# Two causal attention layers in one kernel: the value sums of full key tiles as two products of 256 queries, at two places of a step

### What does this kernel compute?

```python
scores = einsum('bhtd,bhsd->bhts', q, k) / sqrt(8)
scores = where(causal, scores, -inf)
probs  = softmax(scores, axis=-1)
attn   = einsum('bhts,bhsd->bhtd', probs, v)
x = layernorm(x + attn.transpose(0, 2, 1, 3).reshape(b, t, 128) @ Wo + bo)
```

### Which lines change?

`sums` gets a part number. For a full tile, part 0 multiplies queries 0 to 255 of each head and part 1 queries 256 to 511, each with four products; part 0 stands where the whole sums stood, ahead of score 2, and part 1 behind score 3, ahead of the next step's score 0. The semaphore that tells that the sums are done is raised by part 1. Sums of diagonal tiles stay whole, in the first place.

```diff
-            def sums(L, g, u, new):
+            def sums(L, g, u, new, part):
...
+                if part == 0:
...
+                        pe.wait_ge(s_exp, FILL[L, g, u, 3] + 1)
...
+                cols = slice(part * CH // 2, (part + 1) * CH // 2)
+                (tile, _, _), = tiles
+                for j in range(4):
+                    mm = pe.matmul(OT[32 * j:32 * j + 32, cols], Vq[:, tile, j, :], probs[:, u % SLOTS, j, cols],
+                                   start=(tile == 0 and part == 0), stop=False, skip_group_check=True)
+                if part:
+                    mm.then_inc(s_pv, 1)
...
                 scores(L, g, u, 0)
                 max_blocks(0)
                 scores(L, g, u, 1)
-                if u >= LAG:
-                    sums(L, g, u - LAG, new)
-                elif not new:
-                    sums(L, g - 1, NSTEP + u - LAG, False)
+                sums_before(0)
                 if u in rows_at and (more or not rows_at[u][0]):
                     max_rows(L, g + rows_at[u][0], rows_at[u][1])
                 scores(L, g, u, 2)
...
                 scores(L, g, u, 3)
+                sums_before(1)
```

More of the change, by code:

```diff
@@ L653, in scores @@
                 mm.then_inc(s_st, 1)
-            def sums(L, g, u, new):
+            def sums(L, g, u, new, part):
                 G = QUADS * L + g
                 c, tiles = STEPS[u]
[L659 to L662, removed]
-                if u in DIAG:
[L664 to L672, removed]
+                if part == 0:
+                    if u == STEP0[c]:
+                        if not (new and c == 0):
+                            pe.wait_ge(s_oe, NC * G + c)
+                        pe.wait_ge(s_vq, NC * G + c + 1)
+                    if u in DIAG:
+                        pe.wait_ge(s_tri, len(DIAG) * G + DIAG.index(u) + 1)
+                    else:
+                        pe.wait_ge(s_exp, FILL[L, g, u, 3] + 1)
+                if u in DIAG:
+                    if part == 0:
+                        for tile, t0, col in tiles:
+                            for j in range(4):
+                                mm = pe.matmul(OT[32 * j:32 * j + 32, t0:CH], Vq[:, tile, j, :],
+                                               probs[:, u % SLOTS, j, col:col + CH - t0], start=(tile == 0),
+                                               stop=(u in LAST and tile == tiles[-1][0]), skip_group_check=True)
+                        mm.then_inc(s_pv, 1)
+                    return
+                cols = slice(part * CH // 2, (part + 1) * CH // 2)
+                (tile, _, _), = tiles
+                for j in range(4):
+                    mm = pe.matmul(OT[32 * j:32 * j + 32, cols], Vq[:, tile, j, :], probs[:, u % SLOTS, j, cols],
+                                   start=(tile == 0 and part == 0), stop=False, skip_group_check=True)
+                if part:
+                    mm.then_inc(s_pv, 1)
@@ L687, in max_blocks, with sums_before @@
                             max_block(L, g + ahead, b)
+                def sums_before(part):
+                    if u >= LAG:
+                        sums(L, g, u - LAG, new, part)
+                    elif not new:
+                        sums(L, g - 1, NSTEP + u - LAG, False, part)
                 scores(L, g, u, 0)
@@ L718, in attention @@
                 for u in range(NSTEP - LAG, NSTEP):
-                    sums(L, QUADS - 1, u, False)
+                    for part in range(2):
+                        sums(L, QUADS - 1, u, False, part)
             def turn_sums(L, tile):
```

### Where does the old version spend its time?

One profiled execution on the slowest core, in us unless ns is written; L12 is line 12 of the kernel. 1 busy time (PEld: TensorE's weight loads), 2 busy tenths in 40 slices (PEclk: granted clock), 3 DMA queues, 4 the chain that ended last, 5 costly groups with the idle time before them and its releaser, 6 DMA issues.

```text
span 1113.5 us, 19845 instructions
## 1 busy us (share of the span) xinstructions
PE 981.2 (88%) x7264; PEld 374.9 (34%) x7264; DVE 782.8 (70%) x1078; ACT 697.4 (63%) x1368; POOL 166.5 (15%) x323
## 2 busy tenths in 40 slices
PE   6487889989999899895788899899989999999996
PEld 3222323232232324373222332323323233445544
DVE  5988899988888873347978889898899923301302
ACT  2144788877787878743346878778888877412210
POOL 6211102112110221312100121112102211000000
PEclk9558999999999999998659999999999989999998
DMA  6650101011010000007100010100100000000000
GB/s 207 219 202 1 38 17 30 16 31 37 2 44 24 16 1 1 1 30 233 45 2 23 22 38 16 31 23 16 45 16 23 2 1 1 0 1 1 19 1 19
DMA packets 38027, 41.55 MB, mean 37 GB/s; under 512 B 4272, under 2 KB 36272, under 8 KB 37808
## 3 DMA queue, kind: packets, MB, share of 16 engines
q1 hardware_dynamic: 36080, 32.72, 9.3%
q10 hardware_dynamic: 1856, 7.61, 1.9%
HBM read 26.29 MB, written 13.63 MB: 36 GB/s over the span
## 4 chain that ended last, share of the span: by engine, by line
PE 66%; DVE 22%; issue 6%; ACT 3%; DMA 1%; SPq 1%; POOL 0%; DVEq 0%; POOLq 0%; ACTq 0%
PE OT L669 21%; DVE maxp L1058 17%; PE ST L651 15%; PE ST L845 10%; PE MX L616 7%; PE MX L622 2%; PE MX L782 2%; PE MX L731 2%; ACT mrow L888 1%; PE ST L796 1%; ACT work L911 1%; PE ST L834 1%; PE ST L572 1%; PE ST L633 1%; DVE X L1102 1%
## 5 line engine op out<-in xcount | busy, mean ns | idle before, releaser
L911 ACT ACTIVATE work<-ST 128x512 f32<-128x512 f32 (+1 forms) x1152 | 577.4, 577 | 186.1 <-PE ST L651 182.4
L1058 DVE TENSOR_REDUCE maxp<-MX 128x2 f32<-128x1024 f32 (+2 forms) x576 | 640.1, 1161 | 75.0 <-PE MX L622 41.2
L669 PE MATMUL OT<-work,Vq 128*32 128x512 f32 (+3 forms) x2560 | 306.0, 561 | 1.9 <-POOL work L480 1.9
L616 PE MATMUL MX<-Kn,Qn 48*128 48x512 bf16 (+3 forms) x768 | 180.4, 377 | 57.6 <-DVE maxp L1058 50.1
L651 PE MATMUL ST<-Qn,Kn 51*128 51x512 bf16 (+3 forms) x768 | 212.2, 364 | 8.2 <-ACT mrow L888 3.7
L616 PE MATMUL MX<-Kr,Qr 48*128 48x512 bf16 (+3 forms) x512 | 122.9, 377 | 27.5 <-DVE maxp L1058 27.4
L651 PE MATMUL ST<-Qr,Kr 51*128 51x512 bf16 (+3 forms) x512 | 140.2, 363 | 3.7 <-ACT work L911 1.5
L651 PEld LDWEIGHTS ST<-Qn,Kn 51*128 51x128 bf16 x768 | 59.6, 98 | 160.6 <-ACT work L911 117.0
L845 PE MATMUL ST<-work,W 128*128 128x512 f32 x256 | 110.2, 592 | 0.0
L477 POOL TENSOR_TENSOR waited<-mhalf 128x4 f32<-128x4 f32 x96 | 19.0, 198 | 517.1 <-ACT work L911 517.1
L622 PE MATMUL MX<-tri 64*128 64x128 bf16 (+1 forms) x1024 | 88.6, 214 | 0.0
(11 more groups left out here) (103 smaller groups left out, 600.9 us busy)
## 6 DMA issues: line engine op xcount, KB each, us to landing
Kr<-k_all SPq DMA_DIRECT2D x64, 96.0 KB, 2.3
Qn<-q_all SPq DMA_DIRECT2D x48, 96.0 KB, 2.3
Kn<-k_all SPq DMA_DIRECT2D x48, 96.0 KB, 2.3
W<-pack ACTq DMA_DIRECT2D x1, 3658.0 KB, 14.3
q_all<-O SPq DMA_DIRECT2D x8, 384.0 KB, 2.6
k_all<-O SPq DMA_DIRECT2D x8, 384.0 KB, 3.3
q_all<-O SPq DMA_DIRECT2D x8, 256.0 KB, 3.0
k_all<-O SPq DMA_DIRECT2D x8, 256.0 KB, 3.3
```

Of the source, the lines that this page charges most:

```text
L616: mm = pe.matmul(dst[h], Q[rows, a, at + i * P:at + (i + 1) * P], K[rows, a, k * CH:k * CH + width], start=True, stop=k < c)
L669: mm = pe.matmul(OT[32 * j:32 * j + 32, t0:CH], Vq[:, tile, j, :], probs[:, u % SLOTS, j, col:col + CH - t0], start=(tile == 0), stop=(u i ...
L911: act.activation(probs[:, u % SLOTS, j, 0:WIDTH[u]], ST[:, fill % RING, 0:WIDTH[u]], ACT.Exp).then_inc(s_exp, 1)
L1058: dve.reduce_max(maxp[:, c % 2, heads, k].rearrange("p (a h) -> p h a", h=2), MX[:, 2 * (b % BUFS):2 * (b % BUFS) + 2, 0:pairs * width].re ...
```

### How fast was the old version?

| | us |
|---|---|
| median of 3 runs (1108.46 to 1115.69) | 1111.26 |
| profiled execution, own time | 1115.28 |
| profiled execution, span of its instructions | 1113.5 |
| TensorE busy | 981.2 (88%) |
| VectorE busy | 782.8 (70%) |
| ScalarE busy | 697.4 (63%) |

### Faster or slower?

New time over old: 0.972, so faster.

| | before | after |
|---|---|---|
| median | 1112.41 (4 runs, 1108.46 to 1115.69) | 1079.93 (4 runs, 1074.31 to 1086.16) |
| ratio | | 0.972, interval 0.968 to 0.976 |
| profiled execution, own time / span | 1115.28 / 1113.5 | 1083.81 / 1082.0 |
| mean granted clock of that execution | 0.938 | 0.944 |

The change is faster by 2.8%. The forecast of 1092.4 had the sign and the mechanism and was 12 us too slow; the median lies on the very edge of the range, which began at 1080.

A forecast was written before the change was run, and what follows sets the result against it. TensorE and VectorE wait for each other in a loop through the whole sums. Terms: -6.2 - 6.8 + 1.5 - 12.2 + 4.8 = -18.9 us, from 1111.26 to 1092.4; range 1080 to 1107, the forecast's own 1086 to 1099.

The forecast's parts named there:

- The loop: Middle-quad step: score 2, its exponential, score 1, whole sums, score 2 again, 2.39 us; halves would cut it.
- Steps 5 to 9: VectorE's gaps there close but for 0.45 at step 8: -1.03 us, counted 6 times, in second to last quads.
- Steps 12 to 18: Gaps close but for 0.9 at chunk 3's diagonal blocks; step 19's score 0 comes 0.85 us earlier, all 8 quads.
- Step 19: Waits for nothing, so it pays the split's extra TensorE work: +0.245 us, in 6 quads.
- The last quads: From step 19 on TensorE has nothing to wait for, so halves are paid in full: +2.4 us per layer.
- The other steps: Steps 0 to 4, 10, 11, 20 to 22 and 35 keep their order and shift whole.
- Steps 23 to 35: Laid as steps 21 to 35: gaps of 3.8 us, 1.65 left; -2.04 carried to the next quad, 6 times.
- First quads: Steps 0 to 13 of each layer's first quad: between -1.8 and +3.0 us for both layers, taken as 0.
- one dip: A dip of the granted clock within a quad costs 1.3 us; left in the range.
- The gaps did not move to the early block: Rival: VectorE starves before early blocks instead of late ones, only large gaps give something: 1109, chance 0.17.
- TensorE did not become the bound: Rival: edges and second weight loading make halves 0.65 us or more, nothing closes in middle quads: 1120, chance 0.09.
- The third rival: Half of the gaps left at masked blocks close too, 1.5 us per quad, 6 times: 1083, chance 0.12.

The follow-up runs named there:

- experiment 2: Changed kernel, but both half sums stand together in the first place, where the whole sums stood: 1117.57, ratio 1.004 to the kernel before.
- experiment 3: Changed kernel, but full tiles' sums are whole and all in the second place, behind score 3: 1103.67, ratio 0.993 to the kernel before.
- experiment 1: Changed kernel, but sums are whole again from step 19 on in each layer's last quad: 1076.22, ratio 0.969 to the kernel before.
- Experiment 5: Changed kernel, but sums whole at step 19 of every quad and from step 19 on in last quads: 1073.25, ratio 0.967.
- experiment 4: Changed kernel, but steps 0 to 13 of each layer's first quad keep whole sums: 1081.65, ratio 0.976 to the kernel before.
- experiment 8: Changed kernel, but halves only at steps 23 to 34 of each layer's first three quads, whole sums elsewhere: 1099.86, ratio 0.990.
- the second measurement: The changed kernel measured again with no edit: 1083.02 against 1110.21 for the kernel before, ratio 0.973.

### Why was the prediction right, and where not?

**The loop was right.** Half sums hold TensorE 0.57, as the earlier trace rows had them; a full step takes 2.22 to 2.24, at and just under the 2.24 to 2.28 forecast; a middle quad takes 88.74 (about 89.4); VectorE's idle time in it fell by 3.3 (forecast 3.7), and its busy time by another 1.1, as fed reductions overlap; and experiments 2 and 3 each bring back 2.39 to 2.40 by giving up one part of the change, the second place or the cut. The loop of the prediction, 0.43 + 0.60 + 0.05 + 0.31 + 1.00, holds for whole sums at either place.

**The terms that held.** Steps 5 to 9: -1.02, forecast -1.03. Steps 12 to 18: -0.92, forecast -0.85. Step 19: +0.24, forecast +0.245. The last quads: +2.33 against before, +2.37 against experiment 1, forecast +2.4, with 3.02 for a step with output stages (3.00).

**The step that failed.** "The other steps (0 to 4, 10, 11, 20 to 22, 35) keep their order and shift whole": steps 20 to 22 do not. They took 0.33 less, 6 times, 2.0 us. Their order is kept, but a spacing in it held a wait: score 1 of step 20 stood 0.59 behind score 0 because its bank, that of step 19's score 2, had been filled late behind whole sums. Experiment 5 puts the wait back by the edit at step 19.

**A term that was too small.** Steps 23 to 35 gave -2.33 instead of -2.04, 6 times, 1.7 us. The diagonal blocks kept 1.45 us of gaps against 1.65 laid; the difference is one gap, 0.27 instead of 0.48, in step 26, which took 2.25 us before, would take 2.49 with the 0.24 of the split, and took 2.29. I read this as a bank wait of the same kind (its score 1 stands 0.27 behind score 0 instead of 0.45), but no run puts it back by itself, so that is not shown.

**First quads.** -0.5 and -0.4 for steps 5 to 13, forecast 0 (experiment 4).

Together: 6 x (-1.02) - 6 x 0.92 for the middle and last quads' steps 12 to 18, -1.8 for steps 14 to 18 of the two first quads, 6 x 0.24, 6 x (-0.33), 6 x (-2.33), 2 x 2.33 and -0.9 make -24.2 us where -18.9 was forecast.

**The rest is for the most part clock.** Every record of the granted clock is 1.00 or 0.50, so the part of a run at the lower of TensorE's two levels is 2 x (1 - mean clock) x span. In the four runs of the changed kernel it was 121, 130, 99 and 103 us (spans 1082.0, 1084.4, 1072.5, 1074.2; clocks 0.944, 0.940, 0.954, 0.952): 11.9 us of span lie between the ends, 0.38 for each us at the lower level. Over 30 runs of the kernel before it was 117 to 150, with 0.36 per us; over 10 of the changed one 99 to 130, with 0.39. Lines through both sets lie 26.3 us apart at 125 us. So of the 32 between the medians 24 are shown step by step, some 2 more come at equal clock and could not be put to a step, and some 6 are, by these lines, less time at the lower level. At equal clock the change would have come out near 1086; that the median fell lower still, to the edge of the range, is not the prediction's doing, which had given the clock 1.3 us, for one dip.

**The rivals.** The gaps did not move to the early block: VectorE's waits for L616 fell from nine to two. TensorE did not become the bound. Its extra work is there: halves side by side cost nothing (experiment 2), the same halves at two places 0.245 per step. By the Trainium skill, TensorEngine Tiling (Array Packing), section Tiling Modes, a change of mode drains the engine; experiment 2 agrees, as its halves have no such change between them. Where TensorE would otherwise wait for VectorE or for a bank, the 0.245 comes out of the wait; at step 19 and in the last quads it doesn't. The third rival gave 1083, near the result, by a mechanism that did not occur: of the gaps that it counts, those left at masked blocks, only 0.2 us per quad closed beyond the forecast, not 1.5. That the time came so near it is luck.

### What carries over to other kernels?

A long product in an engine's in-order stream lengthens every loop that passes through it; cut it, and place the parts so that each loop passes through one of them only, but do so only in the stretches where that engine waits (the last quads lost 2.4 us each by it). When the steps of a changed order are laid out from an old trace, take every copied spacing apart into work and wait first: a wait for a bank that was filled late goes with its cause, also when it shows in the step after. Before a difference of the medians is put down to the code, compare the stretches that ran at the same granted clock.

### What was not expected of the hardware?

The time at the lower clock differs by up to 33 us between runs of one and the same kernel, and makes most of their spread. Where the dips fall is different for each kernel and steadier within one: layer 1's first quad had 0.82 and 0.83 in the kernel before and took 123.38 and 122.46 us in two profiles, and 113.3 to 117.8 in the profiles of all other kernels; layer 0's last quad has a dip in the changed kernel (steps 19 to 34 take 49.34 and 49.36) and none in the one before (41.06 in both). Whole sums in that first quad alone are not the cause (experiments 4 and 8); what is stays open.

In the middle quads there is a pattern. The five profiles of kernels with whole sums, or halves side by side, in steps 5 to 18 of these quads (the two of before, experiments 2, 3 and 8) have a dip in 11 of 20, at 1 to 2.6 us each; the five with halves at two places there (the two of the changed kernel, experiments 1, 4 and 5) in none of 20. So part of what the clock gave may belong to the change. It is not shown: the whole time at the lower clock was the same in the second measurement, and quads with the same steps, which waited alike, had the dip in one place and not in another, so that TensorE's waits, to which the prediction laid the dips, do not decide it alone.
